# A graph network's first layer: messages summed in a stage of their own, or in quarters beside the sending

## The diff under test

The items are cut into four parts of 104 groups. Each part has buckets of its own in `message_rows`, 312 pairs long, so there are 1248 pairs. The stage of the sums is gone: in the message stage's loop, 27 steps (of four groups) behind the sending, three pairs are read back with each group sent, by addresses held in a row in SBUF; VectorE makes three of their six one-hots and ScalarE the other three (Abs, then Relu); TensorE sums them after the group's own products; VectorE adds. 308 of the 416 groups of sums run beside sends, 108 after the last. Each part's last pairs are zeroed during the part before, seven pairs in a step, where before the unsure tail of the table was zeroed at the start (13.7 MB). The bucket stage counts and scans each part by itself. Tiles of several stages now lie in the memory of the sums, which is held from the start; `src_lows` becomes bf16.

```diff
@@ -35,12 +35,14 @@
 ITEMS = ROWS
 W = 4
 ALIGN = 2 * P
-SEEN = (ITEMS - TILES + 1) * P
-PG = 4
-PGROUPS = -(-((SEEN + TILES * (ALIGN - 1)) // ALIGN) // PG // 2) * 2
-PAIRS = PGROUPS * PG
-SURE = SEEN // ALIGN
-SPOTS = PAIRS * ALIGN
+PARTS = 4
+SPAN = ITEMS // PARTS
+PG = 3
+PAIRS = SPAN // W * PG
+assert PAIRS >= (SPAN * P + TILES * (ALIGN - 1)) // ALIGN
+SPOTS = PARTS * PAIRS * ALIGN
+FILLS = 7
+PB = -(-PAIRS // P)
...
@@ -472,8 +475,8 @@
         def _(act):
             act.wait_ge(k.zeroed, 1)
 
-            act.dma_start(k.table_d[SURE * ALIGN:(PAIRS + 1) * ALIGN, :].rearrange("(t p j) d -> p t (j d)", p=P, j=2),
-                          bc(k.zero[:].unsqueeze(1), [P, PAIRS + 1 - SURE, 2 * WIDE])).then_inc(k.emptied, 16)
+            act.dma_start(k.table_d[SPOTS:SPOTS + ALIGN, :].rearrange("(p j) d -> p (j d)", j=2),
+                          k.zero[:]).then_inc(k.emptied, 16)
             act.dma_start(k.x_d[NODES:NODES_P, :], k.zero[0:NODES_P - NODES, 0:D]).then_inc(k.x_copied, 16)
             act.dma_start(k.x_d[0:NODES, :], x).then_inc(k.x_copied, 16)
...
             link_up(dve.tensor_tensor(need[:], upto[:], need[:], ALU.subtract))
-            link_up(dve.tensor_scalar(k.base[:, 0], need[:], float(ALIGN), None, ALU.mult))
-            link_up(dve.tensor_tensor(k.fill_at[:], k.base[0:1, 0], total[0:1, 0:TILES], ALU.add))
-            link_up(dve.tensor_tensor(passed[:], bc(upto[:].unsqueeze(1), [P, PB, TILES]),
-                                      bc(pair_no[:].unsqueeze(2), [P, PB, TILES]), ALU.is_le))
-            link_up(dve.tensor_reduce(pair_tile[:], passed[:], AX, ALU.add))
-            link_up(dve.tensor_scalar(pair_tile[:], pair_tile[:], float(TILES - 1), None, ALU.min))
-            marks["spread"], marks["tile"] = spread_done, n[0]
+            for n in range(PARTS):
+                link_up(dve.tensor_scalar(k.begin[:, n], need[:, n], float(ALIGN), float(n * PAIRS * ALIGN), ALU.mult, ALU.add))
+            link_up(dve.tensor_tensor(k.fill_at[:].rearrange("a (r t) -> a r t", r=PARTS), k.begin[0:1], total[0:1, :, 0:TILES], ALU.add))
+            for n in range(PARTS):
+                link_up(dve.tensor_tensor(passed[:], bc(upto[:, n].unsqueeze(1), [P, PB, TILES]),
+                                          bc(pair_no[:].unsqueeze(2), [P, PB, TILES]), ALU.is_le))
+                link_up(dve.tensor_reduce(found_tile[:, n], passed[:], AX, ALU.add))
+                link_up(dve.tensor_scalar(place[:, n], pair_no[:], float(n * PAIRS), float(ALIGN), ALU.add, ALU.mult))
+            link_up(dve.tensor_scalar(pair_rows[:, 0], found_tile[:], float(TILES - 1), None, ALU.min))
+            link_up(dve.tensor_scalar(past[:], found_tile[:], float(TILES), None, ALU.is_ge))
+            link_up(dve.tensor_scalar(pair_rows[:, 1], place[:], -1.0, float(SPOTS), ALU.mult, ALU.add))
+            link_up(dve.tensor_tensor(past[:], past[:], pair_rows[:, 1], ALU.mult))
+            link_up(dve.tensor_tensor(pair_rows[:, 1], place[:], past[:], ALU.add))
+            marks["spread"], marks["tile"] = spread_done, link_no[0]
 
...
         rows = c.sb("m_rows", [P, RING, W, WIDE])
         high = c.sb("m_high", [STACK, 2, W * P], BF16)
         pick = c.sb("m_pick", [STACK, 2, W * P], BF16)
...
         ps_count = c.ps("m_ps_count", [P, 512])
+        ps_sum = c.ps("m_ps_sum", [P, 2, 512])
+        total = ps_sum[:, :, 0:PG * D].rearrange("p s (q d) -> p s q d", q=PG)
+        chunks = back[:].rearrange("p r q (j d) -> p r (q j) d", j=2)
         wide_in = [c.sem("m_wide_in0"), c.sem("m_wide_in1")]
         members, hots, picks, ranked, read, spots, places, types, masked, summed, rowed, counted = (
...
+        filled, distances, matches, extras, totals, added, emptied = (
+            c.sem("m_" + s) for s in ("filled", "distances", "matches", "extras", "totals", "added", "emptied"))
         block = ctx.enter_context(nc.Block())
...
-        LAST = GS - 1
         STEPS = GS // RING
-        assert STEPS * W * RING == ITEMS
+        PER = STEPS // PARTS
+        assert STEPS * W * RING == ITEMS and PER * PARTS == STEPS
+        LAG = PER + 1
+        SUMS = STEPS
+        LATE = STEPS - LAG
+        MINE = 3
...
         def _(sp):
-            def step(i):
+            def bring(i, r):
+                g, s = RING * i + r, r % 2
+                wait(sp, members, g - 1)
+                wait(sp, picks, g - 1)
+                sp.dma_start(wide[:, s], group(dsts, g).partition_broadcast(P)).then_inc(wide_in[s], 16)
+                sp.dma_start(high[:, s], group(highs, g).partition_broadcast(STACK)).then_inc(wide_in[s], 16)
+
+            def fetch(i, r):
+                h = RING * i + r
+                at = load_numbers(nc, mybir.EngineType.SP, row_of[:, pairs(h)], SPOTS)
+                wait(sp, totals, PG * (h - RING + 1))
+                for q in range(PG):
+                    sp.dma_start(back[:, r, q], k.table_d[bass.ds(at[q], ALIGN), :].rearrange("(p j) d -> p (j d)", j=2)
+                                 ).then_inc(back_in[r], 16)
+
+            def clear(i, n):
+                at = load_numbers(nc, mybir.EngineType.SP, k.fill_at[0:1, bass.ds((i - PER * n) * FILLS + TILES * (n + 1), FILLS)],
+                                  SPOTS - ALIGN)
+                for q in range(FILLS):
+                    sp.dma_start(k.table_d[bass.ds(at[q], ALIGN), :].rearrange("(p j) d -> p (j d)", j=2), k.zero[:]
+                                 ).then_inc(filled, 16)
+
+            def step(i, n, clears, sums):
                 for r in range(RING):
-                    g, s = RING * i + r, r % 2
-                    wait(sp, members, g - 1)
-                    wait(sp, picks, g - 1)
-                    sp.dma_start(wide[:, s], group(dsts, g).partition_broadcast(P)).then_inc(wide_in[s], 16)
-                    sp.dma_start(high[:, s], group(highs, g).partition_broadcast(STACK)).then_inc(wide_in[s], 16)
-            repeat(sp, STEPS, step)
+                    bring(i, r)
+                    if sums:
+                        fetch(i - LAG, r)
+                if clears:
+                    clear(i, n)
+
+            def run(a, b, n, clears, sums):
+                with sp.Fori(a, b) as i:
+                    step(i, n, clears, sums)
+
+            def all_landed(n):
+                for r in range(RING):
+                    sp.wait_ge(landed[r], 16 * W * PER * n)
+
+            CLEARS = TILES // FILLS
+            for n in range(PARTS):
+                first, more = PER * n, n < PARTS - 1
+                step(first, n, more, n >= 2)
+                if n >= 1:
+                    all_landed(n)
+                    step(first + 1, n, more, True)
+                if more:
+                    run(first + 1 + (n >= 1), first + CLEARS, n, True, n >= 1)
+                    run(first + CLEARS, first + PER, n, False, n >= 1)
+                else:
+                    run(first + 2, first + PER, n, False, True)
+
+            def late(i):
+                for r in range(RING):
+                    fetch(i, r)
+            late(LATE)
+            all_landed(PARTS)
+            with sp.Fori(LATE + 1, SUMS) as i:
+                late(i)
 
...
-            def move_on(g, s):
+            def move_on(g, s, n):
                 dve.wait_ge(counted, g + 1)
                 wait(dve, ranked, g)
                 dve.tensor_tensor(k.base[:, 1 - s], k.base[:, s], ps_count[:, 0:TILES], ALU.add).then_inc(based, 1)
 
-            def step(i):
+            def begin(n):
+                wait(dve, based, RING * PER * n + n)
+                dve.tensor_copy(k.base[:, 0], k.begin[:, n]).then_inc(based, 1)
+
+            def choose(i, r):
+                h = RING * i + r
+                dve.wait_ge(back_in[r], 16 * PG * (i + 1))
+                wait(dve, totals, PG * (h - 1))
+                dve.tensor_tensor(match[:, r % 2, 0:MINE], bc(chunks[:, r, 0:MINE, D].unsqueeze(2), [P, MINE, P]),
+                                  bc(k.iota[:].unsqueeze(1), [P, MINE, P]), ALU.is_equal).then_inc(extras, 1)
+
+            def add(h, s):
+                tiles = load_numbers(nc, mybir.EngineType.DVE, tile_of[:, pairs(h)], TILES - 1)
+                dve.wait_ge(totals, PG * (h + 1))
+                for q in range(PG):
+                    wait(dve, added, PG * h + q)
+                    mine = k.rows[:, bass.ds(tiles[q], 1), :].squeeze(1)
+                    dve.tensor_tensor(mine, mine, total[:, s, q], ALU.add).then_inc(added, 1)
+
+            def step(i, n, sums):
                 for r in range(RING):
                     g = RING * i + r
                     matrices(g, r % 2, RING // 2 * i + r // 2)
+                    h = RING * (i - LAG) + r
+                    if sums:
+                        choose(i - LAG, r)
+                    if sums and not (isinstance(h, int) and h == 0):
+                        add(h - 1, (r - 1) % 2)
                     if not (isinstance(g, int) and g == 0):
```

(153 more changed lines are left out.)

146 lines of the change are left out of this document (39 added, 107 removed).

## The computation

```python
def reference(x, src, dst, edge_type_460, ...):
    edge_index = jnp.stack([src, dst])                  # 200000 edges, sorted by dst; 12500 nodes, D = 128
    h = jnp.maximum(_layernorm(x), 0.0)
    row, col = edge_index                               # first layer
    x_col = h[col]                                      # row = src, col = dst
    neigh = x_col * jax.nn.sigmoid(x_col @ Wa_w + Wa_b)
    aggr = jax.ops.segment_sum(neigh, row, num_segments=12500)
    x = x + jnp.tanh(h @ Wn_w + Wn_b + (aggr @ Wg_w + Wg_b))
    h = jnp.maximum(_layernorm(x), 0.0)
    x = x + _L1_gnn_ref(h, ...)                         # second layer: attention over the edges of each dst
    return x
```

## The kernel as it stood

| what | value |
|---|---|
| time, median of three | 5668.92 us (5668.04 to 5672.49) |
| time of the profiled execution | 5665.13 us |
| its span in the profile | 5663.4 us |
| PE, VectorE, ScalarE, GpSimd busy | 67%, 60%, 35%, 59% |
| stretch of the message stage | about 340 to 2555 us |
| stretch of the sum stage | about 2555 to 3182 us |
| stretch of the attention stage | about 3330 to 5600 us |
| DMA | 573.57 MB, mean 101 GB/s |

### Its profile

One profiled execution on the slowest core, in us unless ns is written; L12 is line 12 of the kernel. 1 busy time (PEld: TensorE's weight loads), 2 busy tenths in 40 slices (PEclk: granted clock), 3 DMA queues, 4 the chain that ended last, 5 costly groups with the idle time before them and its releaser, 6 DMA issues. The chain is left out here.

```text
span 5663.4 us, 106183 instructions
## 1 busy us (share of the span) xinstructions
PE 3783.0 (67%) x22212; PEld 2780.1 (49%) x22317; DVE 3384.2 (60%) x9585; ACT 2003.3 (35%) x5010; POOL 3340.3 (59%) x3384
## 2 busy tenths in 40 slices
PE   1366667766666766656777655777777777777774
PEld 1254545555455555545666643444444444444443
DVE  3665555555555555557888666555555555555555
ACT  0111111111111111110000115777777777777774
POOL 1047777777777777770000007777777777777771
PEclk9588787777877788878999865555555555555555
DMA  6643333333333333325767553333333333333334
GB/s 201 136 104 87 89 90 87 89 89 89 90 89 89 88 89 89 89 80 166 194 194 194 147 133 73 79 79 79 75 78 77 77 74 77 77 76 75 78 77 107
DMA packets 493615, 573.57 MB, mean 101 GB/s; under 512 B 88101, under 2 KB 427213, under 8 KB 493204
## 3 DMA queue, kind: packets, MB, share of 16 engines
q1 hardware_dynamic: 308411, 309.61, 21.7%
q0 software_dynamic: 107328, 215.37, 14.7%
q10 hardware_dynamic: 77593, 46.15, 3.1%
HBM read 412.04 MB, written 171.56 MB: 103 GB/s over the span
## 5 line engine op out<-in xcount | busy, mean ns | idle before, releaser
L985 POOL DMA_INDIRECT message_rows<-m_rows,m_place x1664 | 1691.2, 1016 | 538.3 <-issue 468.0
L1458 POOL DMA_INDIRECT g_rows<-h_rows,g_place x1664 | 1607.3, 966 | 558.8 <-issue 420.7
L1627 PE MATMUL g_ps<-g_rows,g_member 128*128 128x129 f32 x3328 | 1200.4, 495 | 433.5 <-DVE acc L1559 257.1
L1627 PEld LDWEIGHTS g_ps<-g_rows,g_member 128*128 128x128 f32 x3328 | 832.6, 311 | 725.5 <-issue 335.9
L972 ACT COPY m_rows<-m_ps_rows 128x512 f32<-128x512 f32 x416 | 243.9, 586 | 1910.2 <-DMA message_rows<-m_rows,m_place 1882.6
L1697 ACT ACTIVATE g_member<-g_away,g_weight,g_minus 128x128 f32<-128x128 f32 x1664 | 820.0, 493 | 61.0 <-ACT g_away L1692 0.8
L1559 DVE SCALAR_TENSOR_TENSOR acc<-acc,g_shrink,g_ps 128x129 f32 x1664 | 576.5, 346 | 374.6 <-DVE acc L1559 191.3
L946 PE MATMUL m_ps_rows<-node_rows,m_member 128*128 x3328 | 635.0, 350 | 133.8 <-issue 132.8
L1692 ACT ACTIVATE g_away<-iota,dst_cols 128x128 f32<-128x128 f32 x1664 | 644.8, 387 | 0.0
L946 PEld LDWEIGHTS m_ps_rows<-node_rows,m_member 128*128 128x128 f32 x3328 | 544.9, 248 | 185.0 <-issue 184.9
L1057 PE MATMUL a_ps<-a_rows,a_pick 128*128 128x128 f32 x3552 | 456.0, 281 | 200.8 <-DVE a_pick L1031 200.8
(11 more groups left out here) (267 smaller groups left out, 4563.1 us busy)
## 6 DMA issues: line engine op xcount, KB each, us to landing
a_rows<-message_rows SPq DMA_DIRECT2D x222, 516.0 KB, 3.7
m_wide<-item_dst SPq DMA_DIRECT2D x416, 128.0 KB
g_wide<-item_dst SPq DMA_DIRECT2D x104, 512.0 KB
m_high<-item_high SPq DMA_DIRECT2D x416, 87.0 KB
message_rows<-m_rows,m_place POOLq DMA_INDIRECT x1664
g_rows<-h_rows,g_place POOLq DMA_INDIRECT x1664
message_rows<-zero ACTq DMA_DIRECT2D x1, 13674.0 KB, 59.1
message_rows<-zero SPq DMA_DIRECT2D x98, 129.0 KB, 5.4
```

The lines of the kernel that those rows point to most:

```text
L985: pool.indirect_dma_start(k.table_d[:], bass.IndirectOffsetOnAxis(place[:, r, t:t + 1], 0), rows[:, r, t, :], None, bounds_check=SPOTS - 1 ...
L1458: pool.indirect_dma_start(rows[:, r, j, 1:D + 2], None, k.h1_d[:], bass.IndirectOffsetOnAxis(place[:, r, j:j + 1], 0)).then_inc(row_in[r], 16)
L1627: pe.matmul(ps[:, j % BANKS, 0:D + 1], member[:, j % SLOTS], rows[:, r, j, 0:D + 1], start=True, stop=True).then_inc(summed, 1)
```

## Expected

GpSimd's sends were taken to pace the message stage, with room on other engines for the 627 us sum stage. 5669 us, less 374 gained, plus 123 for slower sends, gives about 5420 us, between 5290 and 5590.

## Measured

Run time went down by 4.3%.

The changed kernel takes 5425.2 us (median of four, 5421.36 to 5430.26) against 5670.7 us for the kernel before in the same comparison. The ratio is 0.9567, 95% interval 0.955 to 0.9583: about 245 us less. The forecast was 5420 us. The profiled execution of the changed kernel has a span of 5428.5 us.

The account below looks back on a forecast made before the run.

Parts of the forecast that it names:

- Sends keep most of their pace: Message stage, 308 groups with sums beside sends: about 5.7 us per group instead of 5.32, giving 123 us back.
- three engines near 5.3 us in lockstep: Message stage beside sums: three engines each near 5.3 us a group, in lockstep; with delayed landings about 5.7 us.
- landings delayed by the fetches: Message stage: the sums' fetches delay landings of sends, part of the step to about 5.7 us per group.
- Buckets and clears cost about 10 us: Bucket preparation and zeroing of each part's last pairs: about 10 us together.
- A late group takes 2.25 us: Sums after the last send: 108 groups of three pairs at 2.25 us each, 243 us in all.
- TensorE's clock rises with its load: Message stage: 12 more passes add 1.5 us at full clock; the clock rises from 0.79, total near 5 us a group.
- The fear that it would fall to half: Message stage: clock at half, TensorE 7.5 us a group, 680 us more, about 5975 us; chance of any slower result 0.10.
- Half of the one-hots for ScalarE: Late group: VectorE needs 0.46 us for its half of the one-hots; ScalarE, at most four times 0.586 us, stays below 2.35.
- 374 - 123 = 251 us: Whole kernel: 374 us gained if sends kept their pace, less 123 us for slower sends.

## Review

### Why the prediction was right

**The main cause.** The separate stage that read back and summed the messages took 633 us after the last send. GpSimd's sends pace the stage before it and left the other engines and the DMA queues room, so most of the sums now run there: what is left behind the last send is 273 us, the sends grow by 96 us, and 33 us are lost later in a stage that was not changed. With everything kept and only the sums put behind the last send, the kernel took 6120.5 us where the kernel before took 5643.4 on the same chip, a ratio of 1.085 against 0.957 with the overlap. The overlap is the whole gain; taken alone, the new sum is dearer than the old (1062 against 633 us).

**Sends keep most of their pace: the size nearly right, the reasons not.** The forecast put 123 us on the sends, for three engines near 5.3 us in lockstep and for landings delayed by the fetches; 95.7 us were measured. That these are near each other is in part luck. The engines did not come near 5.3 us: beside the sums VectorE was busy 4.3 us of a group (4.7 to 5.0 forecast) and TensorE 4.2 us (about 5 forecast), of the 5.57 us that a group took. The fetches delay nothing: with the read-backs kept and the engines' part of the sums left out, a send stays at 1015 ns (1014 before) and idle time does not grow, at 179 GB/s. Two other things do.

First, SyncE issues seven clears in a row (3.5 us) in front of the next loads; VectorE waits for them, its places come late, and GpSimd idles. With the same clears spread over the step the ratio fell from 0.957 to 0.950, 36 us, and the sends' idle time went back from 438 to 378 us, the value of before.

Second, the sends themselves grew from 1014 to 1046 ns, 40 us over the 1242 beside sums. It is VectorE's new one-hots that lengthen them: the 317 sends that overlapped one took 1216 ns on average, while the 720 that overlapped no one-hots took 977 ns and never over 1 us, although 687 of these ran beside TensorE's matmuls and 353 beside VectorE's adds. With all six one-hots on VectorE the mean was 1056 ns. This is read from what overlaps in the traces; no run left the one-hots alone out. Little is left beside these two causes: on one chip, the kernel with the read-backs alone took 2194.2 us from the first to the last send, and the one with the sums and the clears spread 2237.5 us, 43 us more, about what the longer sends cost.

The Trainium skill, GPSIMD Engine Reference, section 8 (Key points), says that GpSimd shares its SBUF interfaces with VectorE and that VectorE instructions with two SBUF inputs contend there. This trace agrees: the new one-hots read two inputs from SBUF, and the adds, beside which no send grew, read one from SBUF and one from PSUM.

**Buckets and clears cost about 10 us: mis-sized.** The preparation did not grow; the first send even starts 4.4 us earlier. The clears as they are issued cost 36 us, which are part of the 95.7. The forecast counted their number and not their place in a queue that also carries the loads of the next group.

**A late group takes 2.25 us: mis-sized.** It takes 2.53 us (273 us for 108). The forecast took the slowest engine or the bytes at the old 187 GB/s (2.12 us); the read-back as it is done now runs at 151 GB/s. With the read-back alone a group takes 2.44 us, so it is the read-back and not the engines: all one-hots on VectorE left the late phase as long. And in the read-back it is the issuing. Where one DMA of 516 KB was issued for a group, SyncE now reads three addresses (0.67 us) and issues three DMAs of 129 KB, 0.52 us apart; the trace shows it at work without a wait from 2660 to 2900 us of the late phase, where before it waited 409 of 550 us for TensorE. The forecast had no term for the issuing. Cost: about 30 us.

**TensorE's clock rises with its load: right.** The fear that it would fall to half, as in the attention stage, had 5975 us as its price. Beside the sums it was granted 0.97 of 2.4 GHz, nearly all of the time at the upper level (0.79 before, so in part at 1.2 GHz), and TensorE's busy time for a group grew from 3.6 to 4.2 us only, though it does 12 more matmul passes (about 5 us were forecast). With the engines' part of the sums (one-hots, matmuls, adds) left out and the read-backs kept, the clock was 0.81 again. The forecast's reason does not reach further, though: in the attention stage of both kernels TensorE was busy 73 to 74% of the time, about as in the sends beside sums (75%), and was granted 0.51, nearly all of it at the lower level of 1.2 GHz. That the clock rose here rather than fell was not something that the busy share could tell. The step from 0.79 to 0.97 agrees with the Trainium skill, TensorE: Matmul & The Clock Gate, part 1 (What's actually happening), which says that the gate opens for a busy array and closes for an idle one.

**Half of the one-hots for ScalarE: priced right, worth nothing.** VectorE had the room: with all of them on VectorE it is busy 84% beside the sends and the ratio is 0.9556, against 0.9567.

**Not foreseen.** The attention stage, whose code is the same, took 2252.7 us from its first gather to the end of its sums, and 2219.9 before. It was 2241 to 2262 us in all five variants of the changed kernel, and 2219.2 us in the kernel before with its tiles moved in SBUF to where the changed kernel has them. So it comes with the changed program and not with the place in SBUF. Where the instructions lie, and where the DRAM tensors lie, were not tried; the cause is open. The misses nearly cancel: in the traces the start was 14 us better than forecast and the sends 27 us, the sums' stage gave 24 us less and what follows took 34 us more. So 374 - 123 = 251 us were forecast and 245 measured (235 between the two traces); that they lie so close is luck.

### What to carry to other kernels

Where one engine's stream of small transfers paces a stage and the rest is half idle, a following stage that needs only the early results can move beside it, even if it becomes dearer by itself: cut the data so that parts are complete early, and price the part that is left at the end by its own pace. Before counting on it, add up the busy time of every other engine per period, and also the time that the issuing engine needs for its DMAs and their addresses: a burst of issues in front of the next load costs what its bytes do not, and three small DMAs in place of one large one can make the issuing the pace of the stage. Where GpSimd sends, look at which of VectorE's instructions run beside it, and not only at how busy VectorE is. Sharing work between two engines to relieve one is worth something only if that one is at the limit.

### What was not expected of the hardware

- SyncE can be what limits a read-back. Three DMAs of 129 KB at addresses from registers take it 2.4 to 2.5 us a group without a wait, and so reach 151 to 158 GB/s with no sends beside them (DMA share 0.56 to 0.58), where DMAs of 516 KB ran at 187 GB/s (share 0.68) while SyncE waited most of the time.
- An indirect send of 128 rows takes 1014 to 1015 ns on average whether the queues carry 88 or 179 GB/s, and 1046 to 1056 ns with the sums' one-hots on VectorE. The mean hides two kinds: 977 ns for a send beside none of VectorE's one-hots, whatever TensorE does, and 1.2 us on average beside the new ones.
- A stage with unchanged code took 1 to 2% longer in every variant of the changed program, for a reason that is open.
